# Causal masks carried in spare contraction rows, for the first attention of a two-layer block

### What is the reference?

```python
q = (hidden_states @ Wq).reshape(b, s, NUM_HEADS, HEAD_DIM)      # b 4, s 512, 32 heads of 16
kv = hidden_states @ Wkv
k, v = (kv[..., :HEAD_DIM], kv[..., HEAD_DIM:])                  # one head of keys and values for all
scores = jnp.einsum('bqhd,bkd->bhqk', q, k) * scale
bias = slopes[:, None, None] * (pos[None, None, :] - pos[None, :, None]).astype(jnp.float32)
causal = pos[None, :] <= pos[:, None]
scores = jnp.where(causal[None, None], scores + bias[None], -jnp.inf)
attn = jax.nn.softmax(scores, axis=-1)
out = jnp.einsum('bhqk,bkd->bqhd', attn, v).reshape(b, s, h)
```

### What does the change do?

Both masks move into rows of the contraction that exist already. A stack is now filled with 16 blocks of 128 columns: a block is 64 queries of one head and the same 64 queries of another. Rows 62 to 125 of a stack, which were zero, hold a 64x64 identity (`hot`), once for each half of a block. The keys are kept in eight copies `k_of[t][:, r]`, one for each query tile t and each half r; in tile t the copy's rows 62 to 125 hold 0 or -2^100 for the 64 queries of that half. The mask products are gone. The first pass has 16 products for a unit instead of 16 and 11 masks. The second has 14 instead of 11 and 11 masks: one of 512 columns for each query tile beyond the key tile, two of 256 on the diagonal. Pieces of the second pass are now by query tile. The keys get to their rows from PSUM by ScalarE and are copied and masked by ScalarE and VectorE (before, one DMA). A stack is loaded by five DMAs in runs of 64 elements (before, three in runs of 512), and the maxima by two DMAs (before, one); they are transposed in two products instead of four.

```diff
-MASKED = -1e30
+MASKED = -2.0 ** 100
@@ ATT0
-    [(0, (0, 1)), (0, (2, 3)), (1, (0, 1)), (1, (2, 3)), (2, (0, 1, 2, 3)), (3, (0, 1, 2, 3))],
-    (1, 1, 2, 4), (2, 4, 5, 6), 4)
+    [(0, (0, 1)), (0, (2, 3)), (1, (1, 2)), (1, (3,)), (2, (2, 3)), (3, (3,))],
+    None, (2, 4, 5, 6), 4)
@@ max_scores
+                        if not at.own_k:
+                            view = turning[at.at[item] % 3][:, 0:len(heads) * wide].rearrange("p (h k) -> p h k", k=wide)
+                            for i, j in enumerate(heads):
+                                last = pe.matmul(view[:, i, :], queries(at, n)[0:MAX0, block_of(j // 2, qt, j % 2), :, :],
+                                                 k_of[qt][0:MAX0, j % 2, :], start=i == 0, stop=i == len(heads) - 1)
+                            last.then_inc(s["ready"], 1)
+                            continue
@@ max_rows
+                    if not at.own_k:
+                        for i, each in enumerate(maxima_parts(at)):
+                            last = pe.transpose(turning[at.at[item] % 3][0:UH * QT, i * P:(i + 1) * P], each.bitcast(F32), ident[:])
+                        last.then_inc(s["ready"], 1)
+                        return
@@ scores
+                    if not at.own_k:
+                        for b, qt in enumerate(heads):
+                            bank = pS[i % 2][:, b, :].rearrange("p (a q) -> p a q", a=2)
+                            pairs = queries(at, n)[:].rearrange("p (a m) h q -> p a (m h q)", a=2)
+                            first = qt * SHARERS * P
+                            if qt > kt:
+                                last = pe.matmul(bank, k_of[QT - 1][:, 0, tile_of(kt)], pairs[:, :, first:first + SHARERS * P],
+                                                 start=True, stop=True)
+                            else:
+                                for r in range(SHARERS):
+                                    last = pe.matmul(bank[:, :, r * P:(r + 1) * P], k_of[kt][:, r, tile_of(kt)],
+                                                     pairs[:, :, first + r * P:first + (r + 1) * P], start=r == 0, stop=r == SHARERS - 1)
+                        last.then_inc(s["s_ready"], 1)
+                        return
@@ values
+                        if not at.own_k:
+                            moving = pairs_of(kt)[:, j % 2, 0:2 * (SEQ - kt * P)].rearrange("p (m h q) -> p m h q", h=2, q=OWN)[:, :, j // 2, :]
@@ repeat_keys (ScalarE, new)
+                    for t in range(1, QT):
+                        act.copy(k_of[t][:, :, 0:t * P], k_all[:, 0:t * P].bitcast(F32).unsqueeze(1).broadcast_to([P, SHARERS, t * P])
+                                 ).then_inc(k_plain, 1)
@@ VectorE, after the low part of the keys
+                        for t in range(QT):
+                            dve.tensor_tensor(k_of[t][:, :, tile_of(t)],
+                                              k_all[:, tile_of(t)].bitcast(F32).unsqueeze(1).broadcast_to([P, SHARERS, P]),
+                                              mask_rows[:].bitcast(F32), ALU.add).then_inc(k_masked, 1)
@@ GpSimd, at the start
-                for m in [k_all] + list(Qs0):
-                    pool.memset(m[:].bitcast(F32), 0.0).then_inc(zeroed, 1)
+                for m in Qs0:
+                    pool.tensor_copy(m[:].rearrange("p m h q -> p (m h) q"),
+                                     hot[:].unsqueeze(1).broadcast_to([P, 2 * BLOCKS, OWN])).then_inc(zeroed, 1)
@@ load_stack
+                    if not at.own_k:
+                        stack, done = Qs0[n % STACKS], s["loaded"][n % STACKS]
+                        for row, lo, hi in ((0, 2, 2 + 2 * HD), (2 * HD, 2, 2 + HD)):
+                            for p in range(2):
+                                sp.dma_start(stack[row:row + hi - lo, :, p, :].bitcast(F32),
+                                             spread_q["m_"][c, lo:hi, h + 2 * p:h + 2 * p + 2, :].rearrange("r h (b q) -> r (h b) q", q=OWN)
+                                             ).then_inc(done, 16)
+                        sp.dma_start(stack[SLOPE0:SLOPE0 + 2, :, :, :].bitcast(F32), slopes0[c, :, n % 2, :, :, :]).then_inc(done, 16)
@@ load_max
+                    if not at.own_k:
+                        for i in range(2):
+                            row = queries(at, n)[MAX0 + i:MAX0 + i + 1, :, :, :]
+                            sp.dma_start(row.rearrange("o m h q -> o m (h q)").bitcast(F32), nm_rows0[:, i, :].bitcast(F32)
+                                         ).then_inc(s["max_in"], 16)
+                        return
```

More of the change, by code:

```diff
@@ L56 @@
 MAX0 = P - 2
+SLOPE0 = 3 * HD
+HOT0 = MAX0 - OWN
 V0 = 64
+BLOCKS = UH // 2 * QT * SHARERS
 KV_COLS = V0 + HD
@@ L209, in macaron @@
                                       [("probs0", [P, UH, SEQ], F32), ("probs1", [P, UH, SEQ - P], F32)])
-        (k_all, kv_first, vv0), (vv1,) = shared(
-            [("k_all", [P, SEQ], F32R), ("kv_first", [KV_COLS, SEQ], F32R), ("vv0", [P, QT, HD, 2], F32)],
+        (k_all, kv_first, vv0, *k_of), (vv1,) = shared(
+            [("k_all", [P, SEQ], F32R), ("kv_first", [KV_COLS, SEQ], F32), ("vv0", [P, QT, HD, 2], F32)]
+            + [(f"k_of{t}", [P, SHARERS, (t + 1) * P], F32R) for t in range(QT)],
             [("vv1", [P, QT, HEADS, HD, 2], F32)])
@@ L220, in macaron @@
             pair("w_q0", full) + pair("w_kv0", [P, KC, KV_COLS])
-            + [(f"Qs0_{i}", [P, UH, SEQ], F32R) for i in range(STACKS)] + pair("w_o0", full)
+            + [(f"Qs0_{i}", [P, BLOCKS, 2, OWN], F32R) for i in range(STACKS)] + pair("w_o0", full)
             + [("staged", half_w, F32)] + pair("cut", half_w),
@@ L344, in stack_loaded @@
         def stack_loaded(eng, at, n):
-            loads = 5 if at.own_k else 3
+            loads = 5
             eng.wait_ge(AT[at.tag]["loaded"][n % STACKS], (n // STACKS + 1) * loads * 16)
@@ L356, in queries, with keys, half_of, block_of @@
             return (Qs1 if at.own_k else Qs0)[n % STACKS]
-        def keys(at, n, j, rows, cols):
-            return Ks1[n % STACKS][0:rows, j, cols] if at.own_k else k_all[0:rows, cols]
+        def keys(n, j, rows, cols):
+            return Ks1[n % STACKS][0:rows, j, cols]
+        def half_of(t, r):
+            return slice(t * P + r * OWN, t * P + (r + 1) * OWN)
+        def block_of(pair, t, r):
+            return pair * QT * SHARERS + t * SHARERS + r
+        def maxima_place(at, qt, heads):
+            if at.own_k:
+                return neg_max[:, qt, heads[0]:heads[-1] + 1]
+            places = neg_max[:].rearrange("p t h -> p (t h)").rearrange("p (a t r) -> p a t r", a=2, t=QT)
+            return places[:, heads[0] // 2:heads[-1] // 2 + 1, qt, heads[0] % 2:heads[-1] % 2 + 1]
+        def maxima_parts(at):
+            flat = nm_parts[:].rearrange("p t i h -> p (t i h)").rearrange("p (i m) -> p i m", i=2)
+            return flat[:, 0, :], flat[:, 1, :]
         with nc.Block() as block:
@@ L517, in max_scores @@
                             pe.matmul(view[:, i, :], queries(at, n)[0:MAX0, j, tile_of(qt)],
-                                      keys(at, n, j, MAX0, slice(0, wide)), start=i == 0, stop=False)
+                                      keys(n, j, MAX0, slice(0, wide)), start=i == 0, stop=False)
                         pe.matmul(view[:, :, wide - masked:wide], identb[:],
-                                  mask[:].unsqueeze(1).broadcast_to([P, len(heads), masked]),
+                                  causal_own[:].unsqueeze(1).broadcast_to([P, len(heads), masked]),
                                   start=False, stop=True).then_inc(s["ready"], 1)
@@ L537, in scores @@
                     if i == 0:
-                        pe.wait_ge(s["max_in"], (n + 1) * 16)
+                        pe.wait_ge(s["max_in"], (n + 1) * (16 if at.own_k else 32))
                     if n * NP + i >= 2:
                         pe.wait_ge(s["exp_done"], n * NP + i - 1)
+                    if not at.own_k:
[12 more added lines that the diff above has]
+                        return
                     each, wide = at.views[kt], at.queries - kt * at.width
-                    together = 1 if at.own_k else each
+                    together = 1
                     for a in range(0, len(heads), each):
@@ L546, in scores @@
                             j = heads[a + b]
-                            pe.matmul(bank[:, b:b + together, :], keys(at, n, j, P, tile_of(kt)),
+                            pe.matmul(bank[:, b:b + together, :], keys(n, j, P, tile_of(kt)),
                                       queries(at, n)[:, j:j + together, kt * at.width:at.queries], start=b == 0, stop=False)
@@ L670, in _ @@
                     last = pe.transpose(Z[3][:, t * HD:(t + 1) * HD],
-                                        kv_first[V0:KV_COLS, tile_of(t)].bitcast(F32), ident[V0:KV_COLS, V0:KV_COLS])
+                                        kv_first[V0:KV_COLS, tile_of(t)], ident[V0:KV_COLS, V0:KV_COLS])
                 last.then_inc(s["v_ready"], 1)
```

(56 more changed lines are left out.)

54 lines of the change are left out of this document (39 added, 15 removed).

### What does the profiler show before the change?

The page is one execution under the profiler, slowest core; times in us unless marked ns, Lnnn a source line. Parts: engine busy times, 40 slices in busy tenths (PEclk is TensorE's granted clock), DMA queues, the critical chain, the costliest instruction groups (busy, mean ns, idle before and its releaser), DMA issues.

```text
span 384.9 us, 5350 instructions; the slowest of 8 cores (374.2 to 384.9 us)
## 1 busy us (share of the span) xinstructions
PE 322.9 (84%) x2008; PEld 214.1 (56%) x2008; DVE 209.1 (54%) x579; ACT 110.5 (29%) x187; POOL 79.2 (21%) x76
## 2 busy tenths in 40 slices
PE   1797837699989999898589999996689697989596
PEld 1657735344555555445456867895456364655274
DVE  5996419365757577108988265222635373531832
ACT  1340402235544554610121102231024132342010
POOL 7003845455754000000900000030300000000000
PEclk9998978599999999999899969999989897799759
DMA  7960296735744130100500011028905847300001
GB/s 179 217 182 2 61 296 171 266 111 169 225 133 111 32 72 16 32 0 0 221 7 3 2 28 27 2 108 186 221 10 109 159 115 139 75 14 12 0 2 55
DMA packets 16584, 36.26 MB, mean 94 GB/s; under 512 B 4945, under 2 KB 6481, under 8 KB 15514
## 3 DMA queue, kind: packets, MB, share of 16 engines
q1 hardware_dynamic: 13070, 23.33, 25.1%
q0 software_dynamic: 3488, 12.58, 10.2%
HBM read 23.69 MB, written 10.23 MB: 88 GB/s over the span
## 4 chain that ended last, share of the span: by engine, by line
PE 58%; DVE 18%; DMA 16%; SPq 2%; ACT 2%; issue 2%; POOL 0%; ACTq 0%
PE Y L367 11%; PE S L547 9%; PE Y L517 8%; PE Y L562 7%; PE S L367 6%; DMA Ks<-spread_k 5%; DMA Qs<-nm_rows 5%; PE Y L519 3%; DVE neg_max L963 3%; PE S L549 3%; PE S L385 3%; DMA Qs<-spread_q 2%; PE Y L393 2%; DMA x<-in_x 2%; DVE ln_stats L846 2%
## 5 line engine op out<-in xcount | busy, mean ns | idle before, releaser
L963 DVE TENSOR_REDUCE neg_max<-Y 128x1 f32<-128x512 f32 (+3 forms) x136 | 82.6, 654 | 64.7 <-PE Y L519 64.2
L772 ACT ACTIVATE probs<-S 128x1024 f32<-128x1024 f32 (+2 forms) x80 | 62.0, 805 | 35.5 <-PE S L549 35.3
L517 PE MATMUL Y<-k_all,Qs 126*128 126x128 f32 (+3 forms) x128 | 40.1, 416 | 5.8 <-DMA Qs<-spread_q 5.8
L547 PE MATMUL S<-Qs,k_all 128*128 128x512 f32 (+1 forms) x88 | 36.4, 478 | 5.5 <-DMA Qs<-nm_rows 5.0
L562 PE MATMUL Y<-probs,vv 128*32 128x128 f32 (+5 forms) x512 | 39.8, 387 | 1.2 <-ACT probs L772 1.2
L549 PE MATMUL S<-causal_t,identb 128*128 128x128 bf16 (+2 forms) x136 | 35.1, 258 | 0.0
L517 PE MATMUL Y<-Ks,Qs 126*128 126x256 f32 (+1 forms) x64 | 25.7, 491 | 9.4 <-DMA Ks<-spread_k 9.4
L517 PEld LDWEIGHTS Y<-k_all,Qs 126*128 126x128 f32 x128 | 25.1, 215 | 9.1 <-issue 8.4
L547 PEld LDWEIGHTS S<-Qs,k_all 128*128 128x128 f32 x88 | 17.9, 203 | 19.2 <-issue 9.9
L393 PE MATMUL Y<-ident,xhat 128*128 128x128 f32 x88 | 14.3, 309 | 15.9 <-DVE xhat L860 15.9
L547 PE MATMUL S<-Qs,Ks 128*128 128x256 f32 (+3 forms) x128 | 23.9, 312 | 3.7 <-DMA Qs<-nm_rows 3.7
(11 more groups left out here) (211 smaller groups left out, 626.9 us busy)
## 6 DMA issues: line engine op xcount, KB each, us to landing
spread_q<-q_parts SPq DMA_DIRECT2D x4, 512.0 KB, 4.8
Qs<-spread_q SPq DMA_DIRECT2D x8, 256.0 KB
Qs<-spread_q SPq DMA_DIRECT2D x16, 128.0 KB
spread_k<-k_parts POOLq DMA_DIRECT2D x4, 512.0 KB, 3.7
Ks<-spread_k SPq DMA_DIRECT2D x8, 256.0 KB
x<-in_x SPq DMA_DIRECT2D x4, 256.0 KB, 5.1
w_q<-in_wq SPq DMA_DIRECT2D x1, 1024.0 KB, 10.3
w_o<-in_wo SPq DMA_DIRECT2D x1, 1024.0 KB, 11.9
```

The lines of the kernel that those rows point to most:

```text
L517: pe.matmul(view[:, i, :], queries(at, n)[0:MAX0, j, tile_of(qt)], keys(at, n, j, MAX0, slice(0, wide)), start=i == 0, stop=False)
L547: pe.matmul(bank[:, b:b + together, :], keys(at, n, j, P, tile_of(kt)), queries(at, n)[:, j:j + together, kt * at.width:at.queries], start ...
L772: act.activation(probs_of(at, kt, heads), scores_view(at, i), ACT.Exp, scale=SCORE_SCALE).then_inc(s["exp_done"], 1)
L963: dve.tensor_reduce(neg_max[:, qt, heads[0]:heads[0] + m], turning[at.at[item] % 3][:, 0:m * wide].rearrange("p (h k) -> p h k", h=m), AX. ...
```

### How fast was the old version?

| | |
|---|---|
| time, median of 3 runs | 386.49 us (384.13 to 389.39) |
| the profiled execution: its span on the slowest core | 384.9 us |
| spans of the 8 cores in it | 374.2 to 384.9 us |
| TensorE (PE) busy over the span | 322.9 us (84%) |
| VectorE (DVE) busy | 209.1 us (54%) |
| ScalarE (ACT) busy | 110.5 us (29%) |
| mask products, first pass of this attention (L519, 128 rows bf16, causal) | 88, 23.9 us busy |
| mask products, second pass, both attentions (L549) | 136, 35.1 us busy |
| chain that ended last | PE 58%, DVE 18%, DMA 16% |

### Faster or slower?

Change in run time: -0.89%.

| | before | after |
|---|---|---|
| time, median of 20 runs each | 388.35 us | 382.66 us |
| ratio, 95% interval | 1 | 0.9911 (0.9883 to 0.9938) |

The ratio is worth 388.35 x 0.0089 = 3.5 us (2.4 to 4.5), where 10.5 us were forecast. Here is what the page shows of the engines, the slices and the products; L549 is the first pass now, L590 and L594 the second.

What follows compares the result with a forecast made beforehand. TensorE was taken as the limit where the change acts. The terms: 386.5 - 12 (six units) - 1 (first and last unit) + 2.5 (start) = 376 us, with 369 to 385 us in 8 of 10 cases.

Steps and rivals of the forecast that it cites:

- six units run in that state: First attention, steady units with TensorE the limit: 9.7 us each, 2.0 us less, so 12 us over six units.
- The masks' price on TensorE: Steady units: a mask costs about 0.14 us; 22 leave, about 3.0 us, some 0.3 us taken back by product changes.
- First and last unit: The first and the last unit of the first attention together give about 1 us.
- The start: First stack load in runs of 64 elements, first maxima's DMAs queued behind such loads: 2 to 3 us lost.
- The key copies hide behind that load: At the start, building the eight key copies hides behind the first stack load; no time added.
- The strongest way named to the other side: Short runs slow stack loads, holding up 8 units 1 us each, start 4 us: about 398 us; slower by over 2%: 0.08.

### Why the gain was a third of the forecast

The forecast was 376 us, from 386.5; the time was 382.66 us, within the range of 369 to 385, but the gain was 3.5 us and not 10.5.

**Main cause.** The step that failed is "six units run in that state": the forecast gave each of six units (a unit is the work on 4 of the 32 heads) the 2.0 us that the missing masks save TensorE. Only units 5 and 6 gave it (3.8 us together). Units 1 to 4 gave 2.1 us together instead of 8 (48.7 to 46.6 us, medians over the cores). The cause is GpSimd's work on the weights of the later layers. It loads, splits and stores them until about 130 us, and its queue took 31.7% of the DMA engines between 60 and 130 us on one core. The attention's own DMAs share those engines: stack loads (the queries of a unit), row maxima, packed output, inverted sums. With that work held back until the first attention was done, units 1 to 4 took 46.7 us in the kernel before, so it had cost them 2.0 us, and 38.7 us in the changed kernel, where it had cost 7.9 us. So the 8.0 us that were forecast for these units show in full when the weights are held back (46.7 to 38.7 us), and three quarters of it turns into waits when they are not.

**Why the same traffic costs the changed kernel more: in part shown.** In units 1 to 4 the chain that ended last runs through DMAs for 12.1 us a core in the changed kernel and for 2.7 us in the kernel before, which fits a loop with 9.4 us of TensorE work in a unit, instead of 11.65 us, to hide a DMA behind. Two other readings remain. The changed kernel issues 41 DMAs in these units and not 28, and SyncE's issuing stands on the chain for 4.3 us a core where it stood for 0.1 us. With GpSimd's work held back, 38 such DMAs left a unit at 9.7 us on average, near the 9.4 us of TensorE's work, and in the kernel before stack loads in five DMAs and short runs (37 DMAs in these units) took only 0.7 us more with the traffic there; the changed kernel with fewer DMAs was not tried. And holding the weights back takes away GpSimd's arithmetic as well as its DMAs. VectorE's two operations that split the maxima are stretched beside that arithmetic, but in units 1 to 4 by 1.1 us a core in the changed kernel and by 1.8 us in the kernel before, so this goes the wrong way to explain the difference of 5.9 us; DMAs and arithmetic were not tried apart. That SyncE's and GpSimd's DMAs share engines is what the Trainium skill states too (DMA: Bandwidth & Descriptors, section Issuing engines are not separate DMA queues): DMAs of any issuing engine run on the same 16 DMA engines and interleave. The waits agree: in units 1 to 4 TensorE's products waited for DMAs of SyncE's for 3.9 us a core in the changed kernel and 1.1 us in the kernel before, and in neither once GpSimd's DMAs and arithmetic were held back.

**The masks' price on TensorE: near, by two errors that cancel in part.** A unit was put at 9.7 us, 2.0 us less, and took 9.42 us, 2.2 us less, where nothing held it up. But TensorE's own work was put at 9.0 us, with 0.7 us of gaps for the maxima on VectorE and their DMAs, and TensorE is busy for 9.86 of 10 us in such units: its work is about 9.3 us and the gaps 0.1 us. Every mask was priced at the 0.14 us of one behind a product of 512 columns, 3.0 us for 22 masks less 0.3 us. Such products do follow each other after 0.23 us instead of 0.38, but the second pass, with three products more, gave 1.15 us, the first 0.85 us (0.08 us a mask) and the transposes 0.22 us.

**First and last unit: 1 us forecast, about 2 measured.** The first took 1.3 us less from the start of its second pass, the last 0.8 us.

**The start: 2 to 3 us forecast, 3.4 measured, cause as forecast.** The first stack load was to take longer in runs of 64 elements, and the DMAs of the first maxima to queue behind such loads. The first pass begins 1.3 us later after the first cast, the second pass another 2.1 us. With the stack loads alone put back to long runs, 3.1 us came back; with only the loads of the kernel before cut to runs of 64 elements, it lost 2.7 us there. The short runs matter there because the load is waited for. They don't explain the units: with long runs units 1 to 4 still took 47.2 us. The Trainium skill (DMA: Bandwidth & Descriptors, section Specifications) puts the least transfer for full rate at 512 B; the runs of 64 elements are 256 B, and both edits agree in direction. The key copies hide behind that load, as forecast: they end at 48.7 to 50.9 us, and the first product starts at 58.0 to 61.7 us, released by the load. The strongest way named to the other side was that short runs slow the stack loads of every unit. Loads and maxima did hold up units, but only the early ones, and beside another queue's traffic rather than for the runs.

**Not foreseen: 1.5 us before the first cast.** (42.9 to 44.4 us.) GpSimd now fills the stacks by copying from a tile instead of by a memset. While it copies, two small operations of VectorE with two tensor inputs last 3.15 us together instead of 0.34 us, and the normalisation of the first tiles waits for them. With a memset in place of the copies they lasted 0.34 us again, and TensorE's first product came at 8.8 us instead of 10.1 us (8.2 us in the kernel before). At the first cast 0.6 us of that was left; where the rest of the 1.5 us comes from is open.

**A rival that fell: the clock.** The loss in the early units might lie in TensorE's clock and not in the waits. TensorE is granted 0.50, its lower level of 1.2 GHz, from 60 to 80 us on core 4, after long waits. With idle products in the waits it rose to 0.66, and from 0.84 to 1.00 in the next 20 us, but units 1 to 4 took 47.5 us, and the whole kernel came out at 1.0069 (0.9985 to 1.0154) of the kernel before, which is no gain. Only the first unit took 1.6 us less. Why the whole kernel became slower by it is open.

By these terms: 2.1 us from units 1 to 4, 3.8 from units 5 and 6, 2.1 from the first and the last, less 3.4 and 1.5 at the start, make 3.1 us, against 3.5 measured.

### What carries over to other kernels?

A saving on the engine that bounds a loop counts only for the iterations in which nothing else was close behind. Before it is multiplied by their number, look at each of them for what runs beside: here the DMA share of the kernel before was 0.49 to 0.59 between 80 and 120 us and 0.32 in the 20 us after, and the units took nearly the same (12.3, 13.1, 11.7 and 11.7 us on core 4), since TensorE's work covered most of it. And judge overlapping traffic by holding it back in both kernels: held in one alone it tells a cost (19.8 us), not why the change brought so little.

### What did the runs show of the hardware?

How VectorE and GpSimd hinder each other depends on both operations. Beside GpSimd copies of 128x2048 two VectorE operations on 128x1 with two tensor inputs took 3.15 us together for 0.34 us; beside memsets of nearly the same length they didn't change. A VectorE operation with one tensor input of 128x512 was stretched beside those memsets, from 0.53 to 1.86 us, to their end. And the split of the maxima, 0.17 us an operation, took up to 2.3 us, about the length of one GpSimd subtraction (2.33 to 2.40 us). The Trainium skill (GPSIMD Engine Reference, section 1. Specifications) says that GpSimd shares its interfaces to SBUF with VectorE, with contention for VectorE operations that have two SBUF inputs or run in a 2-port performance mode. The copies and the subtraction agree with it for two inputs; beside the memsets such operations were not held up, so there the measurement decides. The cast among the maxima's operations has a single SBUF tensor and was stretched as well (to 2.2 us), as was the operation beside the memsets; whether they ran in a 2-port mode no run here shows.

Cutting the runs to 256 B made the SyncE queue's time grow more than its bytes: between 60 and 130 us on core 4 it moved 4.42 MB in 9974 packets at 30.1% of the engines, where the kernel before moved 4.02 MB in 1894 packets at 20.9%. The runs are what did it: with the stack loads in long runs again the changed kernel's queue moved 4.12 MB in 2616 packets at 20.6%.
